# A graph network's edge-counting stage: row scores by turning a kept tile, the ninth mask made inside the tenth tile, the tenth tile's sums in three parts

## The chip, the cores and the metric

The kernel runs on one core of a Trainium2 chip. A core has five engines that run side by side and meet at semaphores: TensorE (PE, matmuls, with weight loads shown as PEld), VectorE (DVE), ScalarE (ACT), GpSimd (POOL) and SyncE (SP), which issues transfers. The metric is the device time of one execution in microseconds, as the median of several runs.

## The reference, cut to what matters

A graph of 1250 nodes with 768 features has 40000 edges (src, dst). First comes an attention layer with 12 heads of 64, then a norm, then three relational graph layers on a second graph of the same edges, then a norm.

```python
def _L0_gnn_ref(h, W_fc, attn_l, attn_r, W_res, src, dst):
    hh = h.reshape(n, H, D)
    ft = jnp.einsum('nhd,ed->nhe', hh, W_fc)
    a1 = jnp.einsum('nhd,hd->nh', ft, attn_l)
    a2 = jnp.einsum('nhd,hd->nh', ft, attn_r)
    e = jax.nn.leaky_relu(a1[src] + a2[dst], negative_slope=NEG_SLOPE)
    m = jax.ops.segment_max(e, dst, num_segments=n)
    ee = jnp.exp(e - m[dst])
    denom = jax.ops.segment_sum(ee, dst, num_segments=n)
    alpha = ee / denom[dst]
    agg = jax.ops.segment_sum(alpha[:, :, None] * ft[src], dst, num_segments=n)
    res = jnp.einsum('nhd,ed->nhe', hh, W_res)
    return jax.nn.relu((res + agg).reshape(n, H * D))
...
    edge_index = jnp.stack([src, dst])
    x = _layernorm(x + _L0_gnn_ref(x, L0_gnn_W_fc, ...), axis=-1)
    x = _layernorm(x + _L1_gnn_ref(x, node_type_3, edge_index, edge_type_3, ...), axis=-1)
```

`_L1_gnn_ref` is three times `agg + h @ w_root + bias` with a relu, where agg is the mean over the incoming edges of each of three edge types, times that type's weights.

The kernel does not gather along edges. It first counts, for each pair of nodes and each edge type, how many edges there are, and then works with these dense matrices. For attention it needs the sum of the three counts, turned so that dst lies across partitions where the weights want it, and a mask that is 1e30 where there is no edge.

## The kernel before, in words

The program is a row of blocks: at a block's end all engines meet. The change lies in the block of `count_matrices`. Its result feeds the block of `attention`, and that feeds `rgcn_layers`.

**Tiles and windows.** The 1250 destinations are split into NT = 10 tiles of T = 125. A tile has WT = 5 windows of WD = 25 destinations. Edges are sorted by dst, so a window needs only a run of edge chunks. For each chunk of 125 edges DVE makes a one-hot (`one_hots`, L311, `oh_key` at L319), and PE multiplies it in two halves onto the window's two banks (`window`, L490, matmuls at L503). Chunks go in fours: `oh_key` has two sets (windows of even and odd number) of four buffers, and a buffer is made again only when PE has used it. So a window costs one, two or more fours, the more the lower its destinations. A window begins and ends with tiny matmuls of zeros (L487): the first start the sums, the last one tells ACT that it is full. ACT then copies it into `stage` (L405).

**What else PE does within a tile g**, in program order:
- after window 0: `turn_x` (L510), six transposes of the x tile into the banks `tp`
- after window 1: `residual` (L521) and `scores` (L527). `scores` has two loops. L529 makes a1 and a2 with nodes across partitions (125 x 24); L531 makes a1 a second time with heads across partitions (12 x 125)
- after window 4: `turn_sum` of tile g - 1 (L535), ten transposes of `csf` into `tp`. In the last tile it is called twice at the end, for tile 8 and for tile 9.

**ACT** keeps the turned x after window 0 (L382) and, after window 2, the products (`keep_products`, L384): the residual, three small copies of the scores and the row `rawrow` (L393). After window 4 of tile g it does `no_edges` (L414) of tile g - 1: it copies `csf` into `csum` (L417, to uint16) and makes the mask `nbr` from the turned sum (L420). **DVE** adds the three types of tile g - 1 into `csf` (`add_counts`, L324) after the one-hots of window 1 of tile g. For the last tile all this comes after the loop, first mask 8 (the ninth), then the sum, turning and mask 9. **POOL** stores the residual, loads the next x tile and splits `rawrow` into a high and a low part (L209, L211); **SP** transfers these rows (L168) and stores `stage`.

Tiles 1 to 8 run in a hardware loop of four passes over pairs of tiles; tile 0 and tile 9 stand outside. Nothing plans the order: it is that of the program on each engine, held together by the waits.

The tile-9 end of ACT and PE before:

```python
            tile(NT // 2 - 1, 1)
            no_edges(NT // 2 - 1, 0)
            no_edges(NT // 2 - 1, 1)
...
            tile(NT // 2 - 1, 1)
            turn_sum(NT // 2 - 1, 0)
            turn_sum(NT // 2 - 1, 1, True)
```

## Time and profile before

| what | us |
|---|---|
| median of three runs | 2357.75 (2356.49 to 2358.66) |
| the profiled execution | 2353.26 |
| its span | 2351.1 |
| PE busy in the span | 2151.0 (91%) |
| DVE busy | 1207.6 (51%) |
| ACT busy | 786.0 (33%) |
| POOL busy | 515.9 (22%) |

The span is that of the trace; the execution's own time holds 2.16 us more around it. A row of a timeline gives the start, the length, the engine, the source line, the operation, what it writes and reads, how often (rows of the same kind that touch are merged), and in brackets how long its engine had been idle and what ended that; "issue" is idle time in which the engine waited for nothing that the profile shows.

### The profile page before, as it was taken

How to read it: one execution, taken by the hardware profiler on the slowest of the kernel's cores; microseconds unless marked ns; L12 is line 12 of the kernel's file. 1: busy time of each engine (PE TensorE's matmuls, PEld its weight loads, DVE VectorE, ACT ScalarE, POOL GpSimd, SP SyncE). 2: the span in 40 equal slices, each digit the busy share in tenths (PEclk: the TensorE clock that was granted, in tenths of full speed). 3: DMA queues.
4: the chain of work that ended last, by engine and by line, in shares of the span. 5: the costliest groups of instructions: out<-in, count | busy, mean ns of one | idle time of the engine just before them, and what ended most of it. 6: DMA issues, size and time to landing. Idle time of an engine off the chain costs nothing.

```text
span 2351.1 us, 29738 instructions
## 1 busy us (share of the span) xinstructions
PE 2151.0 (91%) x10896; PEld 1806.1 (77%) x10897; DVE 1207.6 (51%) x1846; ACT 786.0 (33%) x1071; POOL 515.9 (22%) x565
## 2 busy tenths in 40 slices
PE   4988856888887799999999999999999999999997
PEld 2544532333333799999999999999999899999997
DVE  7887779999977632323323522332322432334335
ACT  1133337888875411212212411211211321212212
POOL 1000016999997100000000100000100100000000
PEclk8999977999998899999999999999999999999998
DMA  1123323111110544334434424333434424345332
GB/s 51 50 93 100 115 94 103 33 34 34 34 36 28 150 136 106 96 87 108 112 90 109 112 73 106 105 96 93 115 98 115 120 71 114 102 115 143 108 93 78
DMA packets 190931, 214.97 MB, mean 91 GB/s; under 512 B 160498, under 2 KB 164057, under 8 KB 190789
## 3 DMA queue, kind: packets, MB, share of 16 engines
q1 hardware_dynamic: 170015, 108.58, 17.4%
q0 software_dynamic: 20032, 102.21, 14.6%
q10 hardware_dynamic: 767, 2.57, 0.3%
q8 instruction: 80, 1.31, 0.2%
q14 instruction: 37, 0.30, 0.0%
HBM read 182.51 MB, written 30.70 MB: 91 GB/s over the span
## 4 chain that ended last, share of the span: by engine, by line
PE 62%; DVE 3%; DMA 2%; ACT 1%; issue 1%; POOL 0%; ACTq 0%; DVEq 0%
PE banks L1218 32%; PE banks L1190 28%; DMA w_raw<-in_L_gnn_w_root_dram 2%; DVE w_lo L1449 1%; ACT w_hi L1324 1%; PE banks L1242 1%; DVE norm_stats L1421 0%; DVE res L1417 0%; PE banks L1260 0%; DVE tail_stats L1500 0%; DVE h_lo L1480 0%; DVE back L1498 0%; ACT accT L1353 0%; DVE g_lo L1471 0%; DVE h_lo L1442 0%
## 5 line engine op out<-in xcount | busy, mean ns | idle before, releaser
L1190 PE MATMUL banks<-ct_in,h_hi 125*128 125x416 f32 (+1 forms) x1710 | 604.4, 353 | 5.0 <-issue 5.0
L1190 PE MATMUL banks<-ct_in,h_lo 125*128 125x416 f32 (+1 forms) x1710 | 603.6, 353 | 0.0
L1218 PE MATMUL banks<-g_hi,w_hi 128*128 128x416 f32 (+1 forms) x1440 | 513.2, 356 | 6.4 <-DVE g_lo L1471 6.3
L1218 PE MATMUL banks<-g_hi,w_lo 128*128 128x416 f32 (+1 forms) x1440 | 511.2, 355 | 0.0
L1218 PE MATMUL banks<-g_lo,w_hi 128*128 128x416 f32 (+1 forms) x1440 | 507.4, 352 | 0.0
L1449 DVE TENSOR_TENSOR w_lo<-w_raw,w_hi 128x768 fp32r<-128x768 f32 (+1 forms) x228 | 227.8, 1000 | 437.8 <-ACT w_hi L1324 437.7
L1157 POOL DMA_DIRECT2D w_raw<-in_L_gnn_w_rel_dram x171 | 92.0, 538 | 1140.6 <-DVE w_lo L1449 1131.4
L1324 ACT CAST w_hi<-w_raw 128x768 fp32r<-128x768 f32 (+1 forms) x228 | 197.9, 868 | 431.4 <-PE banks L1218 360.5
L1340 ACT CAST g_hi<-gs 128x416 fp32r<-128x416 f32 (+3 forms) x180 | 97.4, 541 | 705.9 <-DVE gs L1459 705.9
L1190 PEld LDWEIGHTS banks<-ct_in,h_hi 125*128 125x128 f32 x1710 | 322.9, 189 | 8.7 <-issue 5.4
L1190 PEld LDWEIGHTS banks<-ct_in,h_lo 125*128 125x128 f32 x1710 | 324.0, 189 | 4.2
L953 PE MATMUL head_sums<-pw,x 125*65 125x512 f32 x720 | 276.1, 533 | 45.7 <-POOL pw L732 29.8
L732 POOL TENSOR_TENSOR pw<-y,csum 125x1250 f32<-125x1250 f32 x120 | 313.4, 2649 | 19.2 <-PE head_sums L953 12.1
L1459 DVE TENSOR_TENSOR gs<-banks,inv 128x416 f32<-128x416 f32 (+3 forms) x180 | 106.6, 592 | 395.1 <-PE banks L1190 395.1
L1218 PEld LDWEIGHTS banks<-g_hi,w_hi 128*128 128x128 f32 x1440 | 272.7, 189 | 15.8 <-DVE w_lo L1449 6.2
L1218 PEld LDWEIGHTS banks<-g_hi,w_lo 128*128 128x128 f32 x1440 | 273.4, 190 | 2.3
L1218 PEld LDWEIGHTS banks<-g_lo,w_hi 128*128 128x128 f32 x1440 | 272.1, 189 | 2.7
L953 PEld LDWEIGHTS head_sums<-pw,x 125*65 125x65 f32 x720 | 97.0, 142 | 218.1 <-issue 168.0
L319 DVE TENSOR_SCALAR oh_key<-iota_key,edge_cols,minus_window 125x750 bf16<-125x750 uint16 x480 | 195.1, 475 | 56.1 <-issue 29.2
L869 DVE SCALAR_TENSOR_TENSOR y<-spreads,a_high,low_spread 125x1250 f32<-125x1250 f32 x120 | 180.4, 1514 | 31.1 <-POOL pw L732 18.0
L503 PE MATMUL win<-oh_key,oh_rem 125*128 125x375 bf16 x960 | 179.0, 328 | 12.8 <-issue 9.0
L857 DVE CUSTOM_DVE_ANT_0 junk<-spreads,nbr 125x1250 bf16<-125x1250 f32 x120 | 171.5, 1452 | 13.5 <-PE spreads L919 13.4
(206 smaller groups left out, 1510.8 us busy)
## 6 DMA issues: line engine op xcount, KB each, us to landing
w_raw<-in_L_gnn_w_rel_dram POOLq DMA_DIRECT2D x117, 384.0 KB, 4.3
ct_in<-s_ct SPq DMA_DIRECT2D x72, 610.4 KB
w_raw<-in_L_gnn_w_rel_dram POOLq DMA_DIRECT2D x54, 448.0 KB, 5.9
s_ct<-ct_stage SPq DMA_DIRECT2D x30, 610.4 KB
w_raw<-in_L_gnn_w_root_dram POOLq DMA_DIRECT2D x39, 384.0 KB, 4.4
w_raw<-in_L_gnn_w_root_dram POOLq DMA_DIRECT2D x18, 448.0 KB, 5.9
low_spread<-s_low SPq DMA_DIRECT2D x11, 610.4 KB
x_tile<-in_x_dram POOLq DMA_DIRECT2D x10, 375.0 KB, 9.0
```

The costliest lines, as they stand in the source:

```text
L319: nc.vector.tensor_scalar(oh_key[:, p, b], iota_key[:].rearrange("e s r d -> e (s r d)"), edge[:, 1, bass.ds(c, 1)], minus_w[:, bass.ds(w, ...
L503: ins = nc.tensor.matmul(win[:, p, m, 0:BANK * KEY], oh_rem[:, bass.ds(q + b // 2, 1), :, b % 2].rearrange("e q s -> e (q s)"), oh_key[:, ...
L732: nc.gpsimd.tensor_tensor(pw[:, u % 3], y[:, Y_AT[u]], csum[:, u % NT], ALU.mult).then_inc(weighed, 1)
L857: nc.vector.tensor_tensor_reduce(junk[:, u % 2], a1 if h else r1, nbr[:, t], 1.0, -NOEDGE / 10, ALU.subtract, ALU.max, tops[:, u:u + 1]).t ...
L869: nc.vector.scalar_tensor_tensor(out=y[:, Y_AT[u]], in0=r1, scalar=a1_high[:, s, h:h + 1], in1=lowb[:, h % 2], op0=ALU.add, op1=ALU.max).t ...
L953: ins = nc.tensor.matmul(po[:, o:o + w], x[:, s, h], pw[:, u % 3, o:o + w], start=s == 0, stop=s == NT - 1)
L1190: ins = nc.tensor.matmul(pb[0:rows, PA, 0:s.w], a, b, start=j == 0, stop=j == len(pairs) - 1)
L1218: ins = nc.tensor.matmul(pb[:, m, 0:s.w], a, b, start=s.first and j == 0, stop=s.last and j == len(parts) - 1)
L1324: nc.scalar.copy(w_hi[:, s.wi % WS, 0:s.mt * 128], w_raw[:, s.wi % 2, 0:s.mt * 128]).then_inc(w_hi_done, 1)
L1340: nc.scalar.copy(g_hi[0:rows, s.gi % 2, 0:s.w], gs[0:rows, 0:s.w]).then_inc(g_hi_done, 1)
L1449: nc.vector.tensor_tensor(w_lo[at], w_raw[:, s.wi % 2, 0:s.mt * 128], f32(w_hi[at]), ALU.subtract).then_inc(w_lo_done, 1)
L1459: nc.vector.tensor_tensor(gs[0:rows, 0:s.w], pb[0:rows, PA, 0:s.w], inv[0:rows, s.slab % 2, 0:s.w], ALU.mult).then_inc(gs_done, 1)
```

## The change

Four edits. (1) `scores` loses its second loop. ACT keeps a1 in `a1_raw` (nodes across partitions), PE turns it after window 3 (`turn_row`) into the place where the second loop had written, and ACT keeps the row there (`keep_row`). The waits are counted anew: six keeps a tile, not five; `turn_x` and `turn_sum` wait only for the residual's keep. (2) In the last tile `turn_sum` of tile 8 and `no_edges` of tile 8 (the ninth mask) come after window 3, ahead of window 4. (3) The sum of tile 9 is added, turned and masked in three parts of 4, 4 and 2 blocks of 125 columns. (4) The last `csum` copy is done by DVE, after its adds.

```diff
@@ -51,6 +51,7 @@
 EPS = 1e-5
 NOEDGE = 1e30
 A1_K = 2 * H
+PARTS = [(0, 4), (4, 8), (8, 10)]
 KH = D1 // 128
 TY = 64 + R
 ROWS = [(0, 418), (418, 416), (834, 416)]
@@ -99,6 +100,7 @@
         attnT = sb("attnT", [HD, 2 * H], F32)
         u = sb("u", [128, KX, 2 * H], F32)
         rawrow = sb("raw_row", [H, T], F32)
+        a1_raw = sb("a1_raw", [T, H], F32)
         splitrow = sb("split_row", [H, 2, T], F32)
         wresT = sb("wresT", [128, 128], F32)
         emb = sb("emb_rows", [R, 128], F32)
@@ -202,10 +204,11 @@
                 if g + 1 < NT:
                     pool.wait_ge(xt_turned, g + 1)
                     pool.dma_start(xs[:], io["x"][(g + 1) * T:(g + 2) * T, :]).then_inc(x_in, 16)
-                pool.wait_ge(proj_kept, 5 * g + 5)
+                pool.wait_ge(proj_kept, 6 * g + 1)
                 pool.dma_start(dram["res"][g * T:(g + 1) * T, :], res[:].rearrange("p m f -> p (m f)")).then_inc(proj_out, 16)
                 if g:
                     pool.wait_ge(rows_out, 32 * g)
+                pool.wait_ge(proj_kept, 6 * g + 6)
                 nc.gpsimd.tensor_copy(splitrow[:, 0].bitcast(F32R), rawrow[:]).then_inc(rows_split, 1)
                 pool.wait_ge(rows_split, 2 * g + 1)
                 nc.gpsimd.tensor_tensor(splitrow[:, 1], rawrow[:], splitrow[:, 0], ALU.subtract).then_inc(rows_split, 1)
@@ -330,6 +333,17 @@
                 dve.wait_ge(half, g + 1)
                 nc.vector.tensor_tensor(csf[:], csf[:], stage[0:T, b, 2], ALU.add).then_inc(summed, 1)
 
+            def add_last():
+                tile_staged(dve, NT // 2 - 1, 1)
+                dve.wait_ge(csum_kept, NT - 1)
+                dve.wait_ge(turned_c, NT - 1)
+                for m, (lo, hi) in enumerate(PARTS):
+                    nc.vector.tensor_tensor(csf[:, lo:hi], stage[0:T, 1, 0, lo:hi], stage[0:T, 1, 1, lo:hi], ALU.add).then_inc(half, 1)
+                    dve.wait_ge(half, NT + m)
+                    nc.vector.tensor_tensor(csf[:, lo:hi], csf[:, lo:hi], stage[0:T, 1, 2, lo:hi], ALU.add).then_inc(summed, 1)
+                dve.wait_ge(summed, NT - 1 + len(PARTS))
+                nc.vector.tensor_copy(csum[:, :, (NT - 1) * T:NT * T], csf[:]).then_inc(csum_kept, 1)
+
             def tile(tt, b, before=None):
                 for i in range(WT):
                     one_hots(tt, b * WT + i)
@@ -341,7 +355,7 @@
                 tile(tt, 1, (tt, 0))
                 tile(tt + 1, 0, (tt, 1))
             tile(NT // 2 - 1, 1, (NT // 2 - 1, 0))
-            add_counts(NT // 2 - 1, 1)
+            add_last()
 
         @block.scalar
         def _(act):
@@ -384,15 +398,19 @@
             def keep_products(g):
                 act.wait_ge(proj_done, g + 1)
                 act.wait_ge(proj_out, g * 16)
-                if not (isinstance(g, int) and g == 0):
-                    act.wait_ge(rows_split, g * 2)
                 nc.scalar.copy(res[:], tp[0:T, 0:2, 0:D // 2]).then_inc(proj_kept, 1)
                 nc.scalar.mul(a1_high[:, bass.ds(g, 1), :], sc[0:T, 0:1, 0:H], 1.0 - SLOPE).then_inc(proj_kept, 1)
                 nc.scalar.mul(a1_low[:, bass.ds(g, 1), :], sc[0:T, 0:1, 0:H], -SLOPE).then_inc(proj_kept, 1)
                 nc.scalar.copy(a2_col[:, bass.ds(g, 1), :], sc[0:T, 0:1, H:2 * H]).then_inc(proj_kept, 1)
+                nc.scalar.copy(a1_raw[:], sc[0:T, 0, 0:H]).then_inc(proj_kept, 1)
+
+            def keep_row(g):
+                act.wait_ge(row_turned, g + 1)
+                if not (isinstance(g, int) and g == 0):
+                    act.wait_ge(rows_split, g * 2)
                 nc.scalar.copy(rawrow[:], sc[0:H, 1, 0:T]).then_inc(proj_kept, 1)
 
-            def tile(tt, b):
+            def tile(tt, b, last=False):
 
                 g = tt * 2 + b
                 act.wait_ge(stored[b], tt * (16 * (R + 1)))
@@ -410,6 +428,10 @@
                         keep_turned(g)
                     if i == 2:
                         keep_products(g)
+                    if i == 3:
+                        keep_row(g)
+                        if last:
+                            no_edges(tt, 0)
 
             def no_edges(tt, b):
                 g = tt * 2 + b
@@ -427,9 +449,11 @@
                 no_edges(tt, 0)
                 tile(tt + 1, 0)
                 no_edges(tt, 1)
-            tile(NT // 2 - 1, 1)
-            no_edges(NT // 2 - 1, 0)
-            no_edges(NT // 2 - 1, 1)
+            tile(NT // 2 - 1, 1, last=True)
+            for m, (lo, hi) in enumerate(PARTS):
+                act.wait_ge(turned_c, NT + m)
+                nc.scalar.activation(nbr[:, NT - 1:NT, lo * T:hi * T], tp[0:T, m:m + 1, 0:(hi - lo) * T], ACT.Relu,
+                                     scale=-NOEDGE, bias=nob[:]).then_inc(tp_free, 1)
 
         @block.tensor
         def _(pe):
@@ -509,9 +533,8 @@
 
             def turn_x(g):
                 pe.wait_ge(x_in, g * 16 + 16)
-                pe.wait_ge(proj_kept, g * 5)
-
                 if not (isinstance(g, int) and g == 0):
+                    pe.wait_ge(proj_kept, g * 6 - 5)
                     pe.wait_ge(tp_free, g * 3 - 3)
                 for k in range(KX):
                     ins = nc.tensor.transpose(tp[:, k // 3, (k % 3) * T:(k % 3 + 1) * T],
@@ -525,25 +548,35 @@
                                      wresT[:], start=True, stop=True)
 
             def scores(g):
+                pe.wait_ge(proj_kept, g * 6)
                 for k in range(KX):
-                    nc.tensor.matmul(sc[0:T, 0, 0:2 * H], xT[:, k // 3, k % 3], u[:, k], start=k == 0, stop=k == KX - 1)
-                for k in range(KX):
-                    ins = nc.tensor.matmul(sc[0:H, 1, 0:T], u[:, k, 0:H], xT[:, k // 3, k % 3],
-                                           start=k == 0, stop=k == KX - 1)
+                    ins = nc.tensor.matmul(sc[0:T, 0, 0:2 * H], xT[:, k // 3, k % 3], u[:, k], start=k == 0, stop=k == KX - 1)
                 ins.then_inc(proj_done, 1)
 
-            def turn_sum(tt, b, last=False):
+            def turn_row(g):
+                pe.wait_ge(proj_kept, g * 6 + 5)
+                nc.tensor.transpose(sc[0:H, 1, 0:T], a1_raw[:], ident[0:T, 0:T]).then_inc(row_turned, 1)
+
+            def turn_last():
+                pe.wait_ge(tp_free, (NT - 1) * 3)
+                for m, (lo, hi) in enumerate(PARTS):
+                    pe.wait_ge(summed, NT + m)
+                    for s in range(lo, hi):
+                        ins = nc.tensor.transpose(tp[0:T, m, (s - lo) * T:(s - lo + 1) * T], csf[:, s], ident[0:T, 0:T])
+                    ins.then_inc(turned_c, 1)
+
+            def turn_sum(tt, b):
                 g = tt * 2 + b
                 pe.wait_ge(summed, g + 1)
 
-                pe.wait_ge(proj_kept, (g + (1 if last else 2)) * 5)
+                pe.wait_ge(proj_kept, (g + 1) * 6 + 1)
                 pe.wait_ge(tp_free, g * 3)
                 for s in range(NT):
                     ins = nc.tensor.transpose(tp[0:T, s // 4, (s % 4) * T:(s % 4 + 1) * T], csf[:, s],
                                               ident[0:T, 0:T])
                 ins.then_inc(turned_c, 1)
 
-            def tile(tt, b):
+            def tile(tt, b, last=False):
                 g = tt * 2 + b
                 for i in range(WT):
                     window(tt, b * WT + i)
@@ -552,6 +585,10 @@
                     if i == 1:
                         residual(g)
                         scores(g)
+                    if i == 3:
+                        turn_row(g)
+                        if last:
+                            turn_sum(tt, 0)
 
             tile(0, 0)
             with pe.Fori(0, NT // 2 - 1) as tt:
@@ -559,9 +596,8 @@
                 turn_sum(tt, 0)
                 tile(tt + 1, 0)
                 turn_sum(tt, 1)
-            tile(NT // 2 - 1, 1)
-            turn_sum(NT // 2 - 1, 0)
-            turn_sum(NT // 2 - 1, 1, True)
+            tile(NT // 2 - 1, 1, last=True)
+            turn_last()
 
 
 def identity(nc, ident):
```

## Rows read from the trace of the kernel before

**Rows 1.** The page's first part: each engine's busy us, share of the span, instructions.
```profile
PE 2151.0 (91%) x10896; PEld 1806.1 (77%) x10897; DVE 1207.6 (51%) x1846; ACT 786.0 (33%) x1071; POOL 515.9 (22%) x565
```

**Rows 2.** Windows view: stretch, length, each engine's busy us, PE's granted clock, DMA share, GB/s.
```profile
302.00:323.10 21.10, 18.69 (x137) 11.88 (x135) 15.21 (x33) 8.60 (x20) 1.44 (x3) 1.00 0.32 110
...
328.50:331.00 2.50, 2.46 (x10) 2.17 (x10) 0.00 (x0) 1.22 (x2) 0.00 (x0) 0.50 0.00 0
```

**Rows 3.** Waits, 60 to 325 us: who waited for whom, total us, times, longest us.
```profile
ACT ct_stage L405 <- PE win L487: 206.2, 49, 32.7
...
DVE oh_key L319 <- PE win L503: 25.5, 27, 3.5
...
PE win L503 <- DVE oh_key L319: 1.6, 6, 0.5
```

**Rows 4.** Timeline of PE, tile 2 after the scores, its last boundary, and tile 4.
```profile
144.95 1.46 PE L531 MATMUL scores<-xT_tile,u 128*12 128x125 f32 x12
146.34 0.20 PE L487 MATMUL win<-zero_a 125*128 125x1 bf16 x2
...
154.16 0.20 PE L487 MATMUL win<-zero_a 125*128 125x1 bf16 x2 [0.92 <-issue]
...
189.03 0.20 PE L487 MATMUL win<-zero_a 125*128 125x1 bf16 x2 [1.76 <-issue]
```

**Rows 5.** Timeline of DVE, one-hots around the third window of tiles 0 to 9.
```profile
80.57 4.78 DVE L319 TENSOR_SCALAR oh_key<-iota_key,edge_cols,minus_window 125x750 bf16<-125x750 uint16 x12 [3.54 <-PE win L503]
...
115.38 4.97 DVE L319 TENSOR_SCALAR oh_key<-iota_key,edge_cols,minus_window 125x750 bf16<-125x750 uint16 x12 [1.12 <-issue]
...
147.07 1.64 DVE L319 TENSOR_SCALAR oh_key<-iota_key,edge_cols,minus_window 125x750 bf16<-125x750 uint16 x4 [0.63 <-PE win L503]
...
270.29 1.64 DVE L319 TENSOR_SCALAR oh_key<-iota_key,edge_cols,minus_window 125x750 bf16<-125x750 uint16 x4 [1.09 <-PE win L503]
...
293.57 1.64 DVE L319 TENSOR_SCALAR oh_key<-iota_key,edge_cols,minus_window 125x750 bf16<-125x750 uint16 x4 [0.43 <-PE win L503]
...
314.31 1.64 DVE L319 TENSOR_SCALAR oh_key<-iota_key,edge_cols,minus_window 125x750 bf16<-125x750 uint16 x4 [0.98 <-issue]
```

**Rows 6.** Timeline of tile 9 around the close of window 3.
```profile
318.40 0.25 ACT L393 COPY raw_row<-scores 12x125 f32<-12x125 f32 x1
...
320.73 0.17 PE L487 MATMUL win<-zero_a 125*128 125x1 bf16 x1
320.96 0.86 ACT L405 COPY ct_stage<-win 126x375 f32<-126x375 f32 x2 [2.31 <-PE win L487]
```

**Rows 7.** Timeline from the last window's close to the next block.
```profile
323.09 1.33 PE L542 MATMUL tp<-ident,csum_f 125*125 125x125 f32 x10
...
324.03 1.26 ACT L417 CAST y<-csum_f 125x1250 uint16<-125x1250 f32 x1
...
325.49 1.46 DVE L329 TENSOR_TENSOR csum_f<-ct_stage 125x1250 f32<-125x1250 f32 x1 [3.39 <-ACT y L417]
...
328.50 2.46 PE L542 MATMUL tp<-ident,csum_f 125*125 125x125 f32 x10 [4.08 <-DVE csum_f L331]
331.00 1.61 ACT L420 ACTIVATE nbr<-tp,noedge_bias 125x500 bf16<-125x500 f32 x3 [1.28 <-PE tp L542]
332.87 0.54 SPq L662 DMA_DIRECT2D wfc<-in_L_gnn_W_fc_dram  x1
```

**Rows 8.** Groups by line and shape: busy us, mean ns of one.
```profile
L225 DVE SCALAR_TENSOR_TENSOR edges_rem<-edges_tile,edges_raw 80x500 f32<-80x500 f32 x1 | 0.7, 674 | 0.0
L216 DVE CAST edges_raw<-edges_raw 80x1500 f32<-80x1500 int32 x1 | 0.9, 937 | 8.3 <-DMA edges_raw<-in_edge_type_dram 8.3
L420 ACT ACTIVATE nbr<-tp,noedge_bias 125x250 bf16<-125x250 f32 x2 | 1.0, 480 | 0.0
```

**Rows 9.** DMA view, 60 to 345 us: a queue's packets, MB, share; a transfer's landing us.
```profile
q8 instruction: 4, 0.07, 0.1%
...
wfc<-in_L_gnn_W_fc_dram SPq DMA_DIRECT2D x1, 16.0 KB, 1.9
```

More of the change, by code:

```diff
@@ L127, in count_matrices @@
         emb_out = sem("emb_out"); emb_zero = sem("emb_zero")
-        proj_kept = sem("proj_kept"); rows_split = sem("rows_split")
+        proj_kept = sem("proj_kept"); rows_split = sem("rows_split"); row_turned = sem("row_turned")
         def tile_staged(eng, tt, b):
```

## The prediction

> **What bounds the kernel now.** I read the page's busy shares first, then the window table over the stage that the change touches, then the waits of that stage, then the time lines of TensorE (PE) and VectorE (DVE) in it. The page gives PE 91% of the span [rows 1], but most of that is the three graph layers, which the change leaves alone. The counting stage runs from 46 to 332.87 us, where the next block begins. In its last full stretch, 302 to 323.1 us, PE is busy 18.69 of 21.1 us and DVE 15.21, both with PE's granted clock at 1.00, so 2.4 GHz [rows 2]. Who waits for whom says it more sharply. From 60 to 325 us DVE stands 25.5 us for PE's use of a one-hot buffer (27 times), and PE stands 1.6 us for DVE [rows 3]. So PE sets the pace, but DVE's whole slack behind it is small. Taking work from PE gives time only until DVE's next stand for PE is gone, and that limit is the core of my sum.
>
> **Row scores: removed.** The second loop of `scores` (L531) issues 12 matmuls a tile for 10 tiles. They overlap: in tile 2 they begin at 144.95 us, and the window's first zero matmul starts at 146.34 with no idle time before it [rows 4], so a tile pays 1.39 us on PE, 13.9 us over ten tiles.
>
> What comes of it is read at DVE. After the scores comes the third window. DVE has its first four one-hots ready and makes the next four only when PE has used the first. In tile 0 DVE stood 3.54 us there [rows 5], so all 1.39 us arrive. From tile 2 to tile 8 it stood there seven times, 0.63 us the first time (147.07), 0.43 the last (293.57) and 1.09 the longest (270.29) [rows 5], in all 5.06, and each less than 1.39 us. When the stand is gone DVE is late next: its four take 1.64 us and PE follows them. So 5.06 us arrive of these. In tile 1 DVE comes from its two adds, starts at 115.38 after "issue" and makes twelve without a stand. In tile 9 a single four follows after 0.98 us of DVE's own issue time [rows 5], and PE's window after it is as short. I count nothing for both. Sum: 1.39 + 5.06 = 6.45, say 6.5 us. The bounds: 1.4 us, if only the long stand is real slack, and 13.9 us, if all of PE's time arrived.
>
> **Row scores: added.** ScalarE (ACT) keeps a1_raw, one more small copy behind its like, and nothing waits behind it. In tile 9 ACT ends the old row copy at 318.65 while PE closes window 3 at 320.90 [rows 6]. The new wait of `turn_row` is thus met some 2.2 us early. On PE `turn_row` is a wait, a weight load and a matmul between windows 3 and 4, ten times. What is queued behind them is window 4, and behind that DVE's buffers. The trace has no such small step there, so bounds. Below: one transpose out of ten that take 1.33 us, 0.12 us [rows 7], or nothing where it runs under PE's register work, as the boundary has 0.92 us of idle "issue" in tile 2 anyway [rows 4]. Above: `turn_x`, six transposes, stands between windows 0 and 1 in the same manner, and the idle behind it went up to 1.76 us in tile 4 (before 189.03), 0.84 more than at the plain boundary [rows 4]. With two small instructions that is 1.1 us; case 3 below takes the whole idle. I take 0.25 us: several sequencer instructions, near the lower row because the step is one transpose. I hold eight of ten tiles on the path, since in the first two DVE makes twelve in a row without a stand [rows 5] and hides it: 2.0 us. If that cover is gone, 2.5 us.
>
> The row copy (0.25 us, [rows 6]) comes on ACT after window 3's evacuation. ACT stood 206.2 us for windows over the stage [rows 3], so it costs nothing until the end. POOL issues the residual store earlier and splits later, the queue of SyncE (SP) gets its two row transfers some 3 us later. They stand ahead of the tile's four stores, which they may push a little where window 4 is short, and their buffer is needed again only two tiles on. In the last tile SP issues them from about 323.6 us on, and the block's end, at about 331, waits for their landing: over 5 us of landing would show.
>
> **The end: mask nine and three parts.** I count from the close of window 3 in tile 9, 320.90 us [rows 6]. Before, window 4 starts 0.48 us later and nothing stands between. ACT copies sum eight 324.03 to 325.29, DVE adds 325.49 to 328.44, PE turns for 2.46 us from 328.50, ACT masks 331.00 to 332.61, and the next block begins at 332.87 [rows 7].
>
> After: PE does `turn_row` (to 321.15), ten transposes, which advance it 1.2 us, and window 4, about 1.5 us with its one-hots ready: 323.9. ACT does the evacuation of window 3 (to 321.82), the row copy (322.1), sum eight (1.26, to 323.3), mask eight (1.61 like mask nine, to 324.9), and only then the evacuation of window 4 (0.85, to 325.8). So DVE starts at about 325.9, 0.4 us **later** than now. Moving mask nine (tile 8's) gives nothing by itself: it takes away the copy that DVE stood for, 3.39 us [rows 7], and puts the evacuation behind the mask in its place.
>
> The parts give it back. On DVE an operation of 500 elements on two inputs takes 0.67 us [rows 8] and the add of 1250 takes 1.46 [rows 7], so 1.05 ns an element: an add of 250 is 0.41, and with the hand-over the parts' adds step by 0.70 and 0.45. Part sums stand at 327.3, 328.7 and 329.6. PE turned ten at a granted clock of 0.50, the 1.2 GHz level, after four idle us [rows 2, 7]: about 0.21 a piece and 0.57 for the last. The last part of two takes 0.8, to 330.4, and its mask, 250 wide, 0.48 [rows 8]: 330.9. Parts one and two are masked before. DVE now does the final copy of 1250. Its kin, a cast of 1500 in SBUF, took 0.937 [rows 8], so 0.8, to 330.4. At an add's pace it takes 1.46, to 331.1. Gain at the end 332.6 − 330.9 = 1.7 us. Bounds: 0.8 us, if each of six hand-overs costs 0.1 more and the copy is slow, and 2.6, if PE keeps the 2.4 GHz level and window 4 is evacuated at once.
>
> The Trainium skill, VectorE: DVE Perf Modes, section "Mode 2×_2P", states that a copy from SBUF to SBUF may use both read ports and give two results a cycle, even in fp32. By the page the copy would take an estimated 0.65 us instead of 0.8. Either is off the last chain, so the sum does not move; the slow copy would make the end 0.2 us later.
>
> **The sum.** 6.5 − 2.0 + 1.7 = 6.2 us. The profiled execution took 2353.26 us (2351.1 span and 2.16 around it); with the change 2347.1. The median of the three runs shown is 4.49 us above that execution, and a difference carries over: 2357.75 − 6.2 = **2351.6 us**. What follows the block is a DVE stream that starts with the block, so it shifts whole.
>
> **Rivals.** (1) *PE's time arrives in full.* For it: DVE stood 25.5 us in all [rows 3]. Against it: at the place in question it stood under 1.1 us in nine tiles [rows 5]. 13.9 − 2.0 + 1.7 = 13.6 us, so 2344.2 us. (2) *The short stands are no slack.* DVE's own issue time, which is as long, takes over, and only tile 0 and the end remain: 1.4 − 2.0 + 1.7 = 1.1 us, 2356.6 us. For it: DVE's idle "issue" of 1.12 and 0.98 us in tiles 1 and 9 [rows 5]. Against it: in tile 2 the third window began the moment the scores ended [rows 4], so its begin hangs on PE alone. (3) *The boundary stalls*, the other side. `turn_row` sits where `turn_x` was followed by up to 1.76 us of idle [rows 4]. If it brought that whole idle to each of ten boundaries, 17.6 us, then 17.6 − 6.5 − 1.7 = +9.4 us, so 2367 us. It decides from 0.8 us a boundary on. Against it: behind the scores the next window's zeros came without any idle [rows 4], so the idle isn't a price of every insertion. (4) *PE's loop begins to wait for its code.* The loop over tile pairs makes four passes, its code is laid out anew, and a pass that waits twice for a small transfer, as long as wfc's 1.9 us [rows 9], pays 3.8 us, in all 15.2: less 6.2, +9, 2366.8 us; once a pass, +1.4 us. Against it: from 60 to 345 us the instruction queue q8 moved only 4 packets [rows 9], so the loop runs from what is there, and its code gets shorter.
>
> On case 4 the Trainium skill has a rule, Runtime: NRT & Kernel Launch, section "Instruction fetch mechanics": a taken branch to a target outside the fetched window waits for a fetch by DMA. The packets of rows 9 show no such waits in the loop before.
>
> **How the numbers follow.** Forecast 0.63, case 1 0.10, case 2 0.18, case 3 0.07, case 4 0.02. About 0.2% (4.7 us) is what a measurement can tell from no change. Of the forecast's share some 0.09 falls short of that, where the transposes cost 4 us instead of 2: same 0.28 (0.09 + 0.18, and half of case 4, which may wait once a pass), faster 0.64 (0.54 + 0.10), slower 0.08. The range reaches up over case 2 and down nearly to case 1, which leaves out half of that, cases 3 and 4 and the edge of case 2, some 0.18: 2345.5 to 2357.5.
>
> **What would show it.** L531 gone, 120 matmuls less. DVE's idle for PE at L319 down from 25.5 to near 19 us. Between windows 3 and 4 a single transpose and under 0.3 us more. The last stretch, from the close of tile 9's window 3 to the next block, 12.0 us before, about 10.3 after; DVE's first part add about 5 us after that close, behind ACT's evacuation. The forecast is wrong if the stands of rows 5 stay while tiles get no shorter, if the boundary idle passes 0.8 us, or if the block after it does not start as much earlier as the sum says.

## The result, and the profile after

The changed kernel takes **2347.81 us** (median of 20 runs, 2343.37 to 2353.52), the kernel before, timed beside it, 2356.91 us (20 runs, 2349.78 to 2362.55). The ratio is 0.9967, with a 95% interval of 0.9959 to 0.9974: 7.8 us less, 6.1 to 9.7. (The two medians lie 9.1 us apart, their means 8.2; all that follows goes by the ratio.) The forecast was 6.2 us less, 2351.6 us. The profiled execution took 2349.35 us, its span 2347.2.

The page's first part, of the kernel after (columns as in [rows 1]):

```profile
PE 2145.8 (91%) x10786; PEld 1795.5 (76%) x10787; DVE 1209.4 (52%) x1851; ACT 785.5 (33%) x1080; POOL 515.3 (22%) x565
```

PE has 110 matmuls less: 120 of the second loop went and ten transposes came. Its busy time fell by 5.2 us only, which is no measure of the gain: busy time differs between two executions of one kernel too (2151.0 us in the first trace of before, 2162.3 in the repeat).

Its waits from 60 to 325 us (who waited for whom, total us, times, longest):

```profile
ACT ct_stage L423 <- PE win L511: 200.9, 48, 32.7
...
DVE oh_key L322 <- PE win L527: 15.5, 16, 3.1
...
PE win L527 <- DVE oh_key L322: 6.9, 15, 0.9
```

Against [rows 3], DVE's idle time for PE fell from 25.5 us in 27 waits to 15.5 in 16, and PE's for DVE rose from 1.6 to 6.9. PE still sets the pace in the first windows of a tile, and DVE now does in the third one. That is seen in the timeline of PE in tile 2 (start, us, engine, line, count, and in brackets the idle time before it and what ended it), where windows are numbered 0 to 4 and the third is window 2:

```profile
142.90 1.39 PE L553 MATMUL scores<-u,xT_tile 128*125 128x24 f32 x12
144.13 0.19 PE L511 MATMUL win<-zero_a 125*128 125x1 bf16 x2
...
144.76 1.65 PE L527 MATMUL win<-oh_key,oh_rem 125*128 125x375 bf16 x8 [0.44 <-DVE oh_key L322]
...
147.93 0.17 PE L511 MATMUL win<-zero_a 125*128 125x1 bf16 x1
...
151.82 0.17 PE L511 MATMUL win<-zero_a 125*128 125x1 bf16 x1
151.94 0.27 PE L558 MATMUL scores<-ident,a_raw 125*12 125x125 f32 x1
...
152.54 0.20 PE L511 MATMUL win<-zero_a 125*128 125x1 bf16 x2 [0.34 <-issue]
```

One loop of scores stands where two stood [rows 4], the window's zeros follow it at once, and then PE is idle 0.44 us for one-hots. Between windows 3 and 4 stands the single transpose of `turn_row`; the zeros of window 4 come 0.55 us after window 3's close (151.99). In the kernel before this boundary had 0.92 us of idle time alone [rows 4].

DVE at the same place, and in tile 0:

```profile
78.50 4.80 DVE L322 TENSOR_SCALAR oh_key<-iota_key,edge_cols,minus_window 125x750 bf16<-125x750 uint16 x12 [1.96 <-PE win L527]
...
144.14 3.18 DVE L322 TENSOR_SCALAR oh_key<-iota_key,edge_cols,minus_window 125x750 bf16<-125x750 uint16 x8 [0.44 <-issue]
```

Tile 0's stand of 3.54 us [rows 5] is 1.96, so all of the 1.39 us arrived. In tile 2 the stand for PE of 0.63 us [rows 5] is gone; DVE now makes eight in a row. Both as forecast.

The end, in the timeline from window 3's close of tile 9:

```profile
317.40 0.17 PE L511 MATMUL win<-zero_a 125*128 125x1 bf16 x1
...
317.63 0.85 ACT L423 COPY ct_stage<-win 126x375 f32<-126x375 f32 x2 [2.23 <-PE win L511]
318.37 0.24 ACT L411 COPY raw_row<-scores 12x125 f32<-12x125 f32 x1
318.52 1.24 ACT L439 CAST y<-csum_f 125x1250 uint16<-125x1250 f32 x1
319.66 1.57 ACT L442 ACTIVATE nbr<-tp,noedge_bias 125x500 bf16<-125x500 f32 x3
...
321.14 0.81 ACT L423 COPY ct_stage<-win 126x375 f32<-126x375 f32 x2
322.04 0.68 DVE L341 TENSOR_TENSOR csum_f<-ct_stage 125x500 f32<-125x500 f32 x1 [3.36 <-ACT ct_stage L423]
323.58 2.83 PE L565 MATMUL tp<-ident,csum_f 125*125 125x125 f32 x10 [3.45 <-DVE csum_f L343]
325.10 0.42 DVE L343 TENSOR_TENSOR csum_f<-csum_f,ct_stage 125x250 f32<-125x250 f32 x1
325.56 0.81 DVE L345 CAST y<-csum_f 125x1250 uint16<-125x1250 f32 x1
326.03 1.04 ACT L455 ACTIVATE nbr<-tp,noedge_bias 125x500 bf16<-125x500 f32 x2 [0.58 <-PE tp L565]
327.33 0.54 SPq L698 DMA_DIRECT2D wfc<-in_L_gnn_W_fc_dram  x1
```

Window 3 closes at 317.57, and the next block begins 9.76 us later, at 327.33; before it was 320.90 to 332.87, 11.97 us [rows 6, 7]. DVE starts its adds 4.47 us after the close, 4.59 before. So the gain stands where the prediction put it: 3.3 us (320.90 − 317.57) ahead of the close and 2.2 behind it in this pair of traces. That is 5.5 us and not 7.8, because the first trace of before was a short one, as a repeat shows next.

### The profile page after: what moved, and what is told of

It is laid out like the page before. It is cut to its first block, busy times and chain, and to the rows that moved or that the text cites. A ratio compares the mean times of both kernels' runs of the same rounds, so it can differ in the third digit from the quotient of the medians.

```text
span 2347.2 us, 29549 instructions
## 1 busy us (share of the span) xinstructions
PE 2145.8 (91%) x10786; PEld 1795.5 (76%) x10787; DVE 1209.4 (52%) x1851; ACT 785.5 (33%) x1080; POOL 515.3 (22%) x565
## 4 chain that ended last, share of the span: by engine, by line
PE 61%; DVE 3%; DMA 2%; ACT 1%; issue 1%; POOL 0%; ACTq 0%; DVEq 0%
PE banks L1254 32%; PE banks L1226 29%; DMA w_raw<-in_L_gnn_w_root_dram 2%; DVE w_lo L1485 1%; ACT w_hi L1360 1%; PE banks L1278 0%; DVE norm_stats L1457 0%; DVE res L1453 0%; PE banks L1296 0%; DVE h_lo L1516 0%; ACT accT L1389 0%; DVE tail_stats L1536 0%; DVE back L1534 0%; DVE g_lo L1507 0%; DVE h_lo L1478 0%
## 5 line engine op out<-in xcount | busy, mean ns | idle before, releaser
L1254 PEld LDWEIGHTS banks<-g_hi,w_hi 128*128 128x128 f32 x1440 | 272.2, 189 | 16.2 <-DVE w_lo L1485 5.3
L1254 PEld LDWEIGHTS banks<-g_lo,w_hi 128*128 128x128 f32 x1440 | 271.6, 189 | 2.7
L527 PE MATMUL win<-oh_key,oh_rem 125*128 125x375 bf16 x960 | 184.7, 332 | 19.3 <-issue 9.6
```

What stands on the lines that cost most here:

```text
L527: ins = nc.tensor.matmul(win[:, p, m, 0:BANK * KEY], oh_rem[:, bass.ds(q + b // 2, 1), :, b % 2].rearrange("e q s -> e (q s)"), oh_key[:, ...
L1254: ins = nc.tensor.matmul(pb[:, m, 0:s.w], a, b, start=s.first and j == 0, stop=s.last and j == len(parts) - 1)
```

## The experiments

Two stretches are compared throughout: *the windows*, from the first window's begin to window 3's close in tile 9, and *the end*, from there to the next block (wfc). An interval is the ratio's, to the kernel before on the same chip; its width is some 4 to 9 us, so a term of one or two us is read from the traces, a sum of them from the times.

**after_again** and **before_again** are the two kernels as they are, taken once more.

> The changed kernel once more. Theory: its counting block ends some 5 us earlier than before (from the close of tile 0's window 0 to the next block's first transfer: 265.7 us before, 260.5 in the profile of the change) and nothing behind the block differs, so the time is 5 to 6 us shorter and the rest of the 7.8 us that the ratio gave is scatter of the layers. Rival: the layers behind the block gain too, so the time is again 8 to 9 us shorter while the block is again 5 us shorter.

Measured: 2347.47 us, ratio 0.9967 (0.9955 to 0.9980). Windows 272.19 us, 271.79 in the first trace; end 9.76 in both. The gain is 7.8 us again, between the 5 to 6 of the theory and the 8 to 9 of its rival; before_again shows why the theory's 5 us was too small.

> The kernel before once more, for a second trace. Theory: the ratio of the change (0.9967) holds some 2 us of scatter beyond what the block shows, so this trace repeats the first: from turn_x of tile 0 to the close of tile 9's window 3 253.6 us within 1 us, from there to the next block 12.0, and the time is within 0.1% of before. Rival: the first trace of before was a short one, and this shows a counting part of 255 us or more, which would explain why the change gained 7.8 us and not 5.

Measured: 2354.79 us, ratio 0.9996 (0.9983 to 1.0010). Windows view (stretch, length, busy us of PE, PEld, DVE, ACT, POOL, then PE's granted clock, DMA share, GB/s) of the repeated kernel before, windows and end:

```profile
46.17:322.89 276.72, 245.16 (x1599) 137.81 (x1599) 220.08 (x496) 79.68 (x188) 20.17 (x39) 0.98 0.26 88
...
322.89:334.76 11.87, 5.31 (x31) 4.27 (x31) 4.11 (x6) 7.18 (x12) 0.00 (x0) 0.74 0.05 18
```

and of the kernel after:

```profile
45.78:317.57 271.79, 237.03 (x1490) 128.68 (x1491) 220.24 (x496) 80.76 (x197) 19.66 (x37) 0.98 0.27 90
...
317.57:327.33 9.76, 5.34 (x32) 4.11 (x31) 5.30 (x10) 6.04 (x12) 0.72 (x2) 0.81 0.05 20
```

PE's busy time is 8 us less over the windows, DVE's the same. The windows of the trace on which the prediction rests took 274.74 us, those of four other kernels with the old scores (before_again, end_only, mask_only, parts_only) 276.18 to 279.34. So that trace was about 2 us short, as the rival in this run's expectation has it, and the windows' gain is 276.7 − 271.6 = 5.1 us (the median of the five old kernels, the mean of the four changed ones) and not the 3 that the first pair shows.

What differs among these traces is PE's granted clock. From 51 us to the end of the windows it was 1.00 throughout in the first trace of before. In before_again, end_only and mask_only it was 0.50, the 1.2 GHz level, in one stretch near window 1 of tile 6, and in parts_only in two. The changed kernels have two such stretches each, evac_warm three. In the kernel after one lies in window 2 of tile 1, behind 0.73 us in which PE stood for one-hots:

```profile
115.40:118.80 3.40, 3.35 (x12) 1.41 (x11) 2.77 (x8) 0.00 (x0) 0.00 (x0) 0.50 0.14 57
```

That window took 6.95 us; in after_again, where the clock stayed at 1.00 there, it took 5.97. Among the old kernels the windows are 1.4 to 2.3 us longer for each such stretch. The changed kernels have 2.25 of them on average, the old ones 1.0. By an estimate from these numbers the clock takes back 2 to 3 us of what the change saves in the windows, and the 5.1 us are what is left. No run held the clock fixed, so this is not shown by an experiment.

**scores_only** has the row scores by turning and the end of before; **end_only** the reverse.

```
scores_only, against the kernel after:
-            add_last()
+            add_counts(NT // 2 - 1, 1)
...
-                        if last:
-                            no_edges(tt, 0)
...
-            for m, (lo, hi) in enumerate(PARTS):
-                act.wait_ge(turned_c, NT + m)
...
+            no_edges(NT // 2 - 1, 0)
+            no_edges(NT // 2 - 1, 1)
...
-            turn_last()
+            turn_sum(NT // 2 - 1, 0)
+            turn_sum(NT // 2 - 1, 1, True)
```

> Only the row scores by turning; mask nine and the sums of the tenth tile are made as before, after the loop. Theory (DVE is late next): -3 to -4.5 us, all in the counting up to the close of the last window, DVE's idle for PE down to about 16 us. Rival (PE's time arrives in full): -12 us.

Measured: 2350.08 us, ratio 0.9980 (0.9970 to 0.9989). Windows 270.92 us, end 11.61; DVE's idle for PE 18.1 us.

```
end_only, against the kernel before:
-            add_counts(NT // 2 - 1, 1)
+            add_last()
...
+                    if i == 3 and last:
+                        turn_sum(tt, 0)
...
-            turn_sum(NT // 2 - 1, 1, True)
+            turn_last()
```

> Only the end: mask nine after window 3 of the tenth tile, its sums in three parts, the last copy on DVE; the row scores by matmuls as before. Theory: from the close of window 3 of tile 9 to the next block 11.97 us before, 9.8 after, so -2.2 us in all; the counting up to that close unchanged. Rival (the end's gain hangs on the row having been turned, or is lost in the barrier): under 0.5 us.

Measured: 2350.46 us, ratio 0.9984 (0.9975 to 0.9994). Windows 276.18 us, end 9.68; DVE's idle for PE 24.8 us, as before.

The halves give 0.20% and 0.16%, 4.7 and 3.8 us, together 8.5: within their intervals the whole 7.8. In the traces each half moves its own stretch alone: scores_only shortens the windows and leaves the end at 11.6, end_only shortens the end and leaves the windows.

**mask_only** and **parts_only** split the end on the kernel before.

```
mask_only, against the kernel before:
+                    if i == 3 and last:
+                        no_edges(tt, 0)
...
+                    if i == 3 and last:
+                        turn_sum(tt, 0)
...
-            no_edges(NT // 2 - 1, 0)
```

> Only mask nine moved to after window 3 of the tenth tile; sums, turning and mask of tile 9 in one piece, the rest as before. Theory: from window 3's close to the next block 11.97 us before; now window 4's evacuation stands behind mask eight on ACT, and DVE starts as late as it did (4.6 us after the close against 4.45 to 4.6 before), so 11.8 to 12.3 us, no gain. Rival (moving the mask is the gain): 10.5 us or less.

Measured: 2356.31 us, ratio 1.0005 (0.9992 to 1.0017). Its timeline after window 3's close at 323.03:

```profile
324.97 1.61 ACT L422 ACTIVATE nbr<-tp,noedge_bias 125x500 bf16<-125x500 f32 x3
326.45 0.87 ACT L405 COPY ct_stage<-win 126x375 f32<-126x375 f32 x2
327.41 1.46 DVE L329 TENSOR_TENSOR csum_f<-ct_stage 125x1250 f32<-125x1250 f32 x1 [3.02 <-ACT ct_stage L405]
...
334.80 0.54 SPq L664 DMA_DIRECT2D wfc<-in_L_gnn_W_fc_dram  x1
```

The mask of the ninth tile sits ahead of the evacuation of the last window, and DVE waits for that evacuation (3.02 us) where it had waited for the copy of sum eight [rows 7]. Its start, 4.38 us after the close, is 0.2 us earlier than before, and the end is 11.77 us.

```
parts_only, against the kernel before:
-            add_counts(NT // 2 - 1, 1)
+            add_last()
...
-            no_edges(NT // 2 - 1, 1)
+            for m, (lo, hi) in enumerate(PARTS):
+                act.wait_ge(turned_c, NT + m)
...
-            turn_sum(NT // 2 - 1, 1, True)
+            turn_last()
```

> Only the tenth tile's sums in three parts and the last copy on DVE; mask nine stays after the loop, the rest as before. Theory: the parts are the whole gain of the end, which needs the move only for nothing: 11.97 us to 9.9 to 10.3. Rival: without the move DVE, and ACT behind mask eight, start later and it is 11 us or more; then move and parts are worth something only together.

Measured: 2352.23 us, ratio 0.9985 (0.9974 to 0.9995).

```profile
329.74 0.68 DVE L339 TENSOR_TENSOR csum_f<-ct_stage 125x500 f32<-125x500 f32 x1 [3.40 <-ACT y L429]
...
335.04 0.54 SPq L685 DMA_DIRECT2D wfc<-in_L_gnn_W_fc_dram  x1
```

Window 3 closes at 325.13 (its last zeros start at 324.96). The block begins 9.91 us later, and DVE starts at +4.61 behind the copy of sum eight, as before. The parts alone bring 2.0 of the 2.2 us.

**no_turn_row** is the kernel after without the transpose and the wait for it. It leaves out the row scores: the row is filled from the residual tile.

```
-                act.wait_ge(row_turned, g + 1)
...
-                nc.scalar.copy(rawrow[:], sc[0:H, 1, 0:T]).then_inc(proj_kept, 1)
+                act.wait_ge(proj_kept, g * 6 + 1)
+                nc.scalar.copy(rawrow[:], res[0:H, 0, 0:T]).then_inc(proj_kept, 1)
...
-                pe.wait_ge(proj_kept, g * 6 + 5)
-                nc.tensor.transpose(sc[0:H, 1, 0:T], a1_raw[:], ident[0:T, 0:T]).then_inc(row_turned, 1)
```

> The changed kernel without turn_row: PE turns nothing after window 3 and nobody waits for it; the row is filled from the residual tile instead, so the row scores are left out and the attention's values differ. Theory: between windows 3 and 4 turn_row costs 0.1 to 0.25 us in the tiles where PE is not behind DVE, so -0.5 to -2 us against the changed kernel. Rival (the boundary was the dear part): -5 us or more.

Measured: 2347.59 us, ratio 0.9966 (0.9953 to 0.9979). Windows 269.47 us. Its timeline of PE at the boundary of windows 3 and 4 of tile 3:

```profile
173.24 0.17 PE L511 MATMUL win<-zero_a 125*128 125x1 bf16 x1
173.58 0.20 PE L511 MATMUL win<-zero_a 125*128 125x1 bf16 x2 [0.18 <-issue]
174.33 1.65 PE L527 MATMUL win<-oh_key,oh_rem 125*128 125x375 bf16 x8 [0.55 <-DVE oh_key L322]
```

and the kernel after at the same place:

```profile
175.59 0.17 PE L511 MATMUL win<-zero_a 125*128 125x1 bf16 x1
...
176.09 0.20 PE L511 MATMUL win<-zero_a 125*128 125x1 bf16 x2 [0.21 <-issue]
176.76 1.84 PE L527 MATMUL win<-oh_key,oh_rem 125*128 125x375 bf16 x8 [0.47 <-DVE oh_key L322]
```

From close (start of the first row + 0.17) to zeros it is 0.17 us without the transpose and 0.33 with it. Over the nine tiles whose boundary has nothing else, 3.27 against 4.04 us (mean of the four kernels that turn the row): 0.09 us a tile. And part of even that is not on the path: PE then stands 0.55 us for one-hots without the transpose, 0.47 with it. In total time the two kernels can't be told apart (2347.59 and 2347.47 us). Its windows are 2.1 us under the changed kernels' mean of 271.6: 0.8 of it lies at these boundaries and 2.0 in its windows 2 (39.90 against 41.9), which stand behind the scores and not behind the transpose. Of the 2.0 some 1.5 are in tile 1 alone (5.14 us against 6.62). There DVE makes its one-hots right behind its two adds, and PE's granted clock stays at 1.00:

```profile
112.24 4.96 DVE L322 TENSOR_SCALAR oh_key<-iota_key,edge_cols,minus_window 125x750 bf16<-125x750 uint16 x12
```

where the kernel after has idle time:

```profile
113.42 3.26 DVE L322 TENSOR_SCALAR oh_key<-iota_key,edge_cols,minus_window 125x750 bf16<-125x750 uint16 x8 [1.26 <-issue]
```

The kernel before, which has no transpose either, shows 1.12 us of such idle time there [rows 5]. Whether its absence is the transpose's doing or scatter of one trace isn't settled; the times don't show it.

**one_add_before** and **one_add_after** make the first add of a sum one column wide, so that DVE is 1.4 us a tile faster, in the kernel before and in the changed one. They leave edge type 0 out of the sums.

```
-                nc.vector.tensor_tensor(csf[:], stage[0:T, b, 0], stage[0:T, b, 1], ALU.add).then_inc(half, 1)
+                nc.vector.tensor_tensor(csf[:, 0:1], stage[0:T, b, 0, 0:1], stage[0:T, b, 1, 0:1], ALU.add).then_inc(half, 1)
                 dve.wait_ge(half, g + 1)
-                nc.vector.tensor_tensor(csf[:], csf[:], stage[0:T, b, 2], ALU.add).then_inc(summed, 1)
+                nc.vector.tensor_tensor(csf[:], stage[0:T, b, 1], stage[0:T, b, 2], ALU.add).then_inc(summed, 1)
```

> The kernel before with one add of 1250 less a tile on DVE: the sum takes two of the three edge types, so type 0 is left out of it (a one-column add stands in for the semaphore). DVE gives up some 1.4 us in each of nine tiles in the loop, and 1.4 at the end. Theory: PE sets the pace before, so the counting part, 276.7 us in four of five traces from first window to the close of tile 9's window 3, gets at most 3 us shorter, and the end 1.4. Rival (DVE was the bound all along): 10 us or more shorter.

Measured: 2354.37 us, ratio 0.9987 (0.9977 to 0.9998). Windows 273.32 us, DVE's idle for PE 32.3 us. That is 3.4 us under the median of 276.7, but this trace, like the first of before (274.74), has no stretch of low clock in its windows, and against that one it is 1.4.

> The changed kernel with the same add left out in the loop (type 0 missing from nine tiles' sums; the last tile is whole). Theory: in the changed kernel DVE is late next. Its windows 2, which grew from 33.9 to some 42 us in sum over ten tiles, fall back to 35 to 36, and the counting part (271.6 us) gets 5 to 8 us shorter. Rival (the windows grew for another reason, such as the sequencer or the turned row): under 2 us.

Measured: 2345.94 us, ratio 0.9960 (0.9946 to 0.9973). Windows 266.66 us. Its timeline in tile 2:

```profile
142.61 0.19 PE L511 MATMUL win<-zero_a 125*128 125x1 bf16 x2
142.68 2.95 PE L527 MATMUL win<-oh_key,oh_rem 125*128 125x375 bf16 x16
143.36 1.64 DVE L322 TENSOR_SCALAR oh_key<-iota_key,edge_cols,minus_window 125x750 bf16<-125x750 uint16 x4 [0.43 <-PE win L527]
```

With a faster DVE the third window runs through on PE: all sixteen matmuls in 2.95 us, with no wait for a one-hot, and DVE stands for PE again. The ten windows 2 take 35.89 us instead of 41.9 (mean of the changed kernels). 1.5 us of that is tile 1, where PE stands 0.21 us for DVE instead of some 0.75 and the granted clock stays at 1.00. In the kernel before the same edit leaves them at 34.06, against 33.9 to 34.05. So it is DVE that holds window 2, and only since the change.

**row_twice** issues the row loop of the kernel before a second time.

```
+                for k in range(KX):
+                    ins = nc.tensor.matmul(sc[0:H, 1, 0:T], u[:, k, 0:H], xT[:, k // 3, k % 3],
+                                           start=k == 0, stop=k == KX - 1)
```

> The kernel before with its row loop run twice, 12 more matmuls a tile, 1.39 us each on PE. Theory: PE is the bound, so what is added arrives in full where removal arrived by a third: +11 to +14 us, all in the gaps after window 1, with windows 2 as before (33.9 us). Rival (DVE shares the bound evenly): +5 to +7 us.

Measured: 2366.73 us, ratio 1.0056 (1.0037 to 1.0075). In tile 0 the second row loop begins 1.30 us after the first (79.73 and 78.43) and the zeros of window 2 come 1.38 us after it. Windows 288.89 us, 12.2 more than 276.7; the gap that holds the scores grew in nine tiles by 11.6 us, and windows 2 stay at 33.95. Adding PE work here costs nearly all of the 13.9 us, and removing as much gives 6.2 of them ahead of window 3: DVE's small slack limits what a removal brings, and it does not limit what an addition costs.

**evac_warm** changes the end further: window 4's evacuation goes ahead of the ninth mask on ACT, and PE gets twelve matmuls into a window bank that is free by then, so that it isn't idle ahead of the last transposes.

```
                         if last:
-                            no_edges(tt, 0)
+                            keep_sum(g - 1)
+                    if i == 4 and last:
+                        mask(g - 1)
...
             def turn_last():
+                pe.wait_ge(evac[0], NT * WT)
+                for i in range(12):
+                    nc.tensor.matmul(win[:, 0, 0, 0:BANK * KEY], zero[:], oh_key[:, 0, 0, 0:BANK * KEY],
+                                     start=True, stop=True, skip_group_check=True)
```

> The changed kernel with two more edits at the end: ACT evacuates window 4 before it makes mask eight, and PE runs 12 idle matmuls onto a bank that is already evacuated while it waits for the first part. Theory: DVE starts its first part 3.6 us after window 3's close and not 4.5, and PE turns the parts at the 2.4 GHz level (0.12 us a piece, not 0.21), so from that close to the next block 8.2 us, not 9.76: -1.5 us against the changed kernel. Rival: tp, which the parts need, is freed by mask eight, now later, and the clock stays low: 9.5 us or more.

Measured: 2346.37 us, ratio 0.9956 (0.9939 to 0.9972). Windows 271.34 us, end 8.76, where 8.2 was expected.

```profile
317.26 0.17 PE L519 MATMUL win<-zero_a 125*128 125x1 bf16 x1
...
320.46 0.85 ACT L423 COPY ct_stage<-win 126x375 f32<-126x375 f32 x2 [0.84 <-PE win L519]
321.19 1.62 ACT L450 ACTIVATE nbr<-tp,noedge_bias 125x500 bf16<-125x500 f32 x3
321.40 0.68 DVE L341 TENSOR_TENSOR csum_f<-ct_stage 125x500 f32<-125x500 f32 x1 [1.65 <-ACT ct_stage L423]
...
324.15 1.26 PE L577 MATMUL tp<-ident,csum_f 125*125 125x125 f32 x6 [0.54 <-DVE csum_f L343]
...
326.19 0.54 SPq L710 DMA_DIRECT2D wfc<-in_L_gnn_W_fc_dram  x1
```

The evacuation starts before the mask, DVE starts 3.97 us after the close (4.47 in the change), and the six last transposes take 1.26 us against 1.62 in end_only: 0.5 and 0.36 of the 1.0 us. PE's granted clock over the end is 1.00, in the changed kernel 0.81. The end's 1.0 us are in the trace; the ratios of evac_warm and of the change overlap, so the times don't tell the two apart. Of the kernels that leave nothing out it has the lowest median, 10.4 us (6.6 to 14.4) under the one before.

**pool_add** is evac_warm with the first of each tile's two adds moved from DVE to POOL, which is idle there.

```
+                    nc.gpsimd.tensor_tensor(csf[:], stage[0:T, b, 0], stage[0:T, b, 1], ALU.add).then_inc(half, 1)
                 pool.wait_ge(proj_kept, 6 * g + 1)
...
-                nc.vector.tensor_tensor(csf[:], stage[0:T, b, 0], stage[0:T, b, 1], ALU.add).then_inc(half, 1)
```

> The changed kernel with ACT's evacuation of window 4 ahead of mask eight, PE's 12 idle matmuls, and the first of the two adds of tiles 0 to 8 on POOL, which has nothing to do there; the computation is whole. Theory: POOL takes some 2.6 us an add, in time before DVE's, so DVE gives up 1.46 us in nine tiles and the counting part gets 4 to 8 us shorter than 271.6, the time 1 us more from the end. Rival: POOL and DVE get in each other's way at the memory port, one-hots take longer than 0.41 us while POOL adds, and the gain is under 2 us.

Measured: 2355.97 us, ratio 1.0006 (0.9994 to 1.0017). Windows 279.77 us, end 8.44. Its timeline in tile 3:

```profile
162.53 5.70 DVE L328 TENSOR_SCALAR oh_key<-iota_key,edge_cols,minus_window 125x750 bf16<-125x750 uint16 x8 [1.03 <-issue]
164.03 2.42 POOL L212 TENSOR_TENSOR csum_f<-ct_stage 125x1250 f32<-125x1250 f32 x1
166.82 0.49 PE L538 MATMUL win<-oh_key,oh_rem 125*128 125x375 bf16 x2 [1.80 <-DVE oh_key L328]
```

It gives the whole gain back. Windows 2 are at 33.87 us, as one_add_after promises and better, but windows 1 grew from 44 to 58.8. While POOL adds, DVE's one-hots stand still, and PE stands 9.4 us for DVE in the windows 1, where the changed kernels have about 1. The rest comes with the clock: it was 0.50 in five stretches, four of them in windows 1, as here in tile 3 behind the wait of 1.80 us:

```profile
167.50:170.10 2.60, 2.59 (x10) 1.29 (x10) 2.60 (x5) 0.00 (x0) 0.00 (x0) 0.51 0.29 101
```

## Why the prediction held, and where it did not

Each window's first and last zero matmul give its begin and its end (last start + 0.17 us), and from these every stretch of the ten tiles can be summed. "Before" are the five traces with the old scores (both of the kernel before, end_only, mask_only, parts_only), "changed" the four with the new ones (after, after_again, scores_only, evac_warm). The change is the difference of the means, in the last two rows as given above.

| stretch | before, us | changed, us | change | forecast |
|---|---|---|---|---|
| between windows 1 and 2 (scores), all tiles | 36.2 to 36.4 in nine | 23.1 to 23.8 in nine | −14.1 with tile 9 | −13.9 |
| windows 2, ten | 33.9 to 34.1 | 41.1 to 42.7 | +7.9 | +7.4 |
| between windows 3 and 4, nine | 4.6 to 5.4 | 3.8 to 4.3 | −0.8 | +2.0 |
| windows 4, tiles 0 to 8 | 32.2 to 33.5 | 34.2 to 36.0 | +2.4 | 0 |
| windows 3, ten | 39.1 to 40.1 | 40.4 to 41.0 | +0.9 | 0 |
| all windows to the close | 274.7 to 279.3 (median 276.7) | 270.9 to 272.2 | −5.1 | −4.5 |
| the end | 11.97 (first trace), 11.87 | 9.76 | −2.15 | −1.7 |

**Row scores removed: right.** PE gives up 1.41 us a tile (14.1 over ten), 1.39 forecast, and 14.1 − 7.9 = 6.2 us arrive ahead of window 3, against 6.5. By tile it is 1.5 us in tile 0 (1.39 forecast), 5.5 in tiles 2 to 8 (5.06) and nothing in tile 9, as forecast. Tile 1, for which nothing was counted either, lost 0.7. That goes with the clock: scores' gap and window 2 together took 9.7 to 10.0 us in the three traces with the stretch of low clock there, 8.8 in after_again without it, and 8.8 to 9.0 before. DVE's idle time for PE fell further than forecast, to 15.5 to 18.1 us in the four traces instead of some 19, since DVE is late in more windows than the third (below). The reason held too: the stands of [rows 5] were the whole slack, and when they are gone PE waits for the one-hots. one_add_after shows it by taking the wait away. Rival 1 (all of PE's time arrives) needs DVE to have slack at that place, and falls with it; rival 2 (the short stands are no slack) falls because tiles 2 to 8 did get shorter.

**Row scores added: wrong in size and in place.** "turn_row 0.25 us on the path in eight of ten tiles, 2.0 us" is the step that failed. At the boundary that it named the transpose costs 0.09 us a tile (no_turn_row), and the boundary as a whole got shorter by 0.8 us; why its other idle time shrank wasn't tested. The 0.12 us at the low end of the bounds was the right row, and 0.25 was picked for sequencer instructions that no row showed on the path. Rival 3, with 1.76 us at each boundary, was further off still.

**What the sum lacked: windows 3 and 4, and the clock.** Windows 4 grew by 2.4 us, and about half of that is DVE: PE stands 1.1 to 2.2 us for it there, 0 to 0.9 before. Where the other half comes from is open. Windows 3 grew by 0.9 us, but 0.7 of it is tile 9, where the granted clock was 0.50 in two of the four traces (4.79 and 4.67 us, against 3.51 and 3.49 in the two others). The prediction looked only at the window behind the scores, counted the gain as kept from there on, and took the clock to stay at 1.00. This missing loss of 3.3 us and the 2.8 by which the boundary was overcharged nearly cancel, and so the windows came out at −5.1 against −4.5. That is luck: the forecast was nearer than its steps.

**The end: mechanism right, size short by 0.5.** That the moved mask gives nothing was borne out (mask_only: ratio 1.0005, end 11.77 against 11.87), and so was that the parts carry the gain (parts_only: 9.91). The start of DVE was put at 5.0 us after the close, "0.4 us later than now"; it came at 4.47, 0.1 earlier than before. The term of the sum that was mis-sized is ACT's chain: evacuation, row copy, sum eight, mask and evacuation were added up with their full durations, while successive instructions on ACT overlap in the profile by about 0.1 us each. The row copy starts at 318.37 though the evacuation of two starts at 317.63 and takes 0.85, and the cast starts 0.15 us after a copy that takes 0.24. In us from the close: the row copy ends at 1.04 (put at 1.2), sum eight at 2.19 (2.4), mask eight at 3.66 (4.0), the evacuation at 4.38 (4.9). About 0.1 us of the 0.5 are shorter durations (1.57 and 0.81 instead of 1.61 and 0.85), the rest the overlaps. The part adds of 0.68 and 0.42 us and the copy of 0.81 came as estimated (0.67, 0.41, 0.8). The estimate of 0.65 us by the Trainium skill, VectorE: DVE Perf Modes, section "Mode 2×_2P", was 0.16 short for this copy.

**Rivals 3 and 4.** No boundary grew by what `turn_x` shows, and the instruction queue q8 moved 4 packets from 60 to 345 us, as many as before [rows 9]: the loop did not wait for its code.

**The rest.** Of the 5.1 us the table's rows explain 3.8. About 0.6 lie in window 0 of tile 0, which is shorter in the changed kernels (20.9 to 21.3 us, before 21.2 to 21.9) without a cause that was tested, and 0.8 between windows 0 and 1, where `turn_x` stands. That stretch scatters by more (14.0 to 18.0 us over ten tiles in all the kernels that were run, parts_only the longest). What its idle time is, and why it is 1.76 us in one tile and nothing in another, stays open; it was not tried. The stretch behind the block scatters as well, 2015.4 to 2023.7 us over the traces, and nothing in it follows the change. The −7.3 us of the two stretches and the measured −7.8 agree within that.

## What to carry to other kernels

When work is taken off the engine that sets the pace, read the stands of its feeder in every stage behind the cut, not only the first; what arrives is the slack that the feeder still has, and an addition at the same place costs nearly full price. Before two traces are compared, the granted clock of the stretch is to be compared: one stretch at 0.50 more or less is as large as the effects read here. Starts in a chain of one engine's small instructions are to be taken from the rows' start times, since the sum of durations is some tenths too long. Moving a job from one side of a wait to the other gives nothing if the job itself stands ahead of the thing waited for; cutting that thing in parts gave all of the gain here.

## What the runs showed of the hardware

POOL's and DVE's work in SBUF excluded one another. DVE's eight one-hots take 3.18 us in the changed kernel and 5.70 in pool_add, where a POOL add of 2.42 us falls into them: 2.5 us more, the length of that add. DVE did not slow down in proportion, it stood still: one of its one-hots took 3.00 us, and the ones before and behind it 0.47 each (least, median and longest in ns):

```profile
L328 DVE TENSOR_SCALAR oh_key<-iota_key,edge_cols,minus_window x6: 465/475/2995, 162.5 to 167.0; 125x750 bf16<-125x750 uint16 x6
```

The Trainium skill, SBUF — State Buffer, section "Terms", says that DVE and GpSimd arbitrate for a shared port pair, held exclusively for a full instruction, and that the loser is fully blocked; the trace agrees. By it an idle POOL is no free engine for an add while DVE is the late one.

The single transpose between two window loops cost 0.09 us a tile, less than the 0.27 us that its own row shows, since it begins 0.05 us before the last zero matmul of window 3 has ended (151.94 against 151.99) and lies under the boundary's idle time for the rest.

The granted clock differed between executions of one kernel. The first trace of before has no stretch at 0.50 within its windows after 51 us, the repeat has one in tile 6 (from 239.9 us). The windows view of the last transposes, in the kernel after:

```profile
324.40:325.70 1.30, 1.25 (x6) 0.96 (x6) 1.23 (x4) 0.68 (x1) 0.00 (x0) 0.50 0.00 0
```

and in evac_warm:

```profile
324.15:325.40 1.25, 1.17 (x6) 0.80 (x6) 1.18 (x3) 0.69 (x2) 0.00 (x0) 1.00 0.00 0
```

After PE had idled for 3.45 us the granted clock is 0.50, the 1.2 GHz level; after evac_warm's twelve matmuls, with 0.60 us of idle time in one piece, it is 1.00, 2.4 GHz. The same six last transposes take 1.26 us there and took 1.62 in end_only. DVE's part adds set most of that pace: PE stands 0.54 us for them ahead of the six.
